# LayerNorm after Gelu: from one ScalarE and two GpSimd passes to two VectorE passes

**Trace summary.** One profiled execution on the slowest core, in us unless ns is written; L12 is line 12 of the kernel. 1 busy time (PEld: TensorE's weight loads), 2 busy tenths in 40 slices (PEclk: granted clock), 3 DMA queues, 4 the chain that ended last, 5 costly groups with the idle time before them and its releaser, 6 DMA issues.

```text
span 1162.7 us, 14202 instructions
## 1 busy us (share of the span) xinstructions
PE 910.2 (78%) x4360; PEld 665.7 (57%) x4360; DVE 812.4 (70%) x1730; ACT 563.7 (48%) x1399; POOL 463.6 (40%) x390
## 2 busy tenths in 40 slices
PE   4898799989999999974435556777760499999988
PEld 2556578777877787752214334445430377777676
DVE  7784866788677753246773577999979766666554
ACT  3242555565655565673443342222215566666653
POOL 0104645465455634004453116666643154554200
PEclk9999899999999999995555678999975599999999
DMA  5100010101000003013000002000002000000001
GB/s 202 38 0 28 1 36 20 37 1 55 14 24 14 24 1 141 1 47 142 1 0 1 28 0 73 14 14 14 9 0 82 1 6 6 8 8 1 1 1 36
DMA packets 16077, 32.73 MB, mean 28 GB/s; under 512 B 6032, under 2 KB 9360, under 8 KB 14992
## 3 DMA queue, kind: packets, MB, share of 16 engines
q1 hardware_dynamic: 16016, 31.98, 8.2%
HBM read 30.93 MB, written 1.05 MB: 27 GB/s over the span
## 4 chain that ended last, share of the span: by engine, by line
PE 52%; DVE 17%; issue 13%; POOL 10%; ACT 6%; ACTq 1%; DVEq 1%; POOLq 0%; DMA 0%; SPq 0%
PE ps L1628 9%; PE ps L1904 4%; PE ps L1658 4%; PE ps L1621 4%; PE ps L1685 3%; PE ps L1643 3%; PE ps L1939 3%; PE ps L1993 3%; POOL ish L633 2%; POOL iq L637 2%; PE ps L1662 2%; PE ps L1701 2%; PE ps L1672 2%; DVE acc L1498 2%; PE ps L1912 2%
## 5 line engine op out<-in xcount | busy, mean ns | idle before, releaser
L1467 DVE SCALAR_TENSOR_TENSOR acc<-rl,iw,acc 128x128 f32<-128x128 f32 (+1 forms) x128 | 112.1, 933 | 2.1 <-ACT rl L972 2.1
L1628 PE MATMUL ps<-yhi,whi 128*128 128x512 f32 x192 | 90.3, 471 | 20.4 <-DVEq L1159 10.4
L972 ACT ACTIVATE rl<-ps 128x384 f32<-128x384 f32 x64 | 31.3, 490 | 114.2 <-PE ps L1867 113.3
L1628 PE MATMUL ps<-yhi,wlo 128*128 128x512 f32 x192 | 77.9, 406 | 0.0
L1628 PE MATMUL ps<-ylo,whi 128*128 128x512 f32 x192 | 77.8, 405 | 0.0
L670 POOL TENSOR_TENSOR ish<-ish,tabs 128x512 f32<-128x512 f32 x28 | 35.5, 1270 | 89.8 <-DVE ish L1537 89.8
L540 POOL TENSOR_TENSOR rshq<-rshq,tabqs 128x512 f32<-128x512 f32 x16 | 20.5, 1284 | 119.6 <-DVE rshq L1158 119.6
L633 POOL TENSOR_TENSOR ish<-ish,tabs 128x512 f32<-128x512 f32 x36 | 46.6, 1295 | 49.6 <-DVE ish L1458 49.6
L511 POOL TENSOR_TENSOR nf<-nf,nb 128x256 f32<-128x256 f32 x24 | 22.8, 951 | 104.6 <-DVE db L1115 104.6
L1643 PE MATMUL ps<-wo,ot 128*128 128x256 f32 x256 | 60.6, 380 | 0.7 <-ACT ot L760 0.7
L1176 DVE TENSOR_REDUCE negma<-ps 128x2 f32<-128x512 f32 x32 | 22.0, 688 | 51.5 <-PE ps L1662 51.5
(11 more groups left out here) (327 smaller groups left out, 2910.1 us busy)
## 6 DMA issues: line engine op xcount, KB each, us to landing
wst<-in_wset SPq DMA_DIRECT2D x16, 384.0 KB, 3.1
hw<-in_hw SPq DMA_DIRECT2D x1, 4608.0 KB, 14.1
ust<-in_w SPq DMA_DIRECT2D x3, 1024.0 KB, 5.4
wvst<-in_wv SPq DMA_DIRECT2D x4, 512.0 KB, 3.8
wo<-in_wo SPq DMA_DIRECT2D x8, 256.0 KB, 2.7
wtern<-in_w SPq DMA_DIRECT2D x2, 1024.0 KB, 5.8
wi<-in_wi SPq DMA_DIRECT2D x16, 128.0 KB, 2.0
kt<-in_kt SPq DMA_DIRECT2D x4, 256.0 KB, 4.3
```

Of the source, the lines that this page charges most:

```text
L1467: dve.scalar_tensor_tensor(acc[:, tt, 0:width], rl[s][:, cols], wcol, acc[:, tt, 0:width], ALU.mult, ALU.add).then_inc(i_acc, 1)
L1628: last = pe.matmul(out_[:, :], wt[x][:, c, mt * P:(mt + 1) * P], yt[:, c, w * HALF:(w + 1) * HALF], start=(m == 0), stop=(m == 5))
```

**Timings so far.**

| | before |
|---|---|
| median of three runs (lowest to highest) | 1164.37 us (1164.37 to 1164.43) |
| the profiled execution's own time | 1164.49 us |
| its span in the profile | 1162.7 us |
| TensorE (PE) busy | 910.2 us, 78% |
| VectorE (DVE) busy | 812.4 us, 70% |
| ScalarE (ACT) busy | 563.7 us, 48% |
| GpSimd (POOL) busy | 463.6 us, 40% |
| stretch of the eight tiles | about 517 to 644 us of the span |

**Task.**

```python
def _L0_ffn_ref(x, w1, b1, gamma, beta, w2, b2):
    B, S, D, F = (4, 256, 256, 1024)
    EPS = 1e-05
    def activation_quant(x):
        scale = 127.0 / jnp.clip(jnp.max(jnp.abs(x), axis=-1, keepdims=True), EPS, None)
        return jnp.clip(jnp.round(x * scale), -128.0, 127.0) / scale
    ...
    def layernorm(x, gamma, beta):
        mu = jnp.mean(x, axis=-1, keepdims=True)
        var = jnp.var(x, axis=-1, keepdims=True)
        return (x - mu) * jax.lax.rsqrt(var + EPS) * gamma + beta
    h = bitlinear(x, w1, b1)
    h = jax.nn.gelu(h, approximate=False)
    h = layernorm(h, gamma, beta)
    return bitlinear(h, w2, b2)
```

**Patch.** VectorE does the normalization in two scalar-tensor-tensor operations on the Gelu row: (h - mean) * gamma, and then that times rstd, plus beta. The ScalarE pass, the two GpSimd passes and the product of mean and rstd are gone. The first operation does not need the rstd; the second waits for it. GpSimd's sum of the residual and b2 (`xb`), which was ordered behind VectorE through the passes that are gone, now waits for a semaphore (`e_x2`) of the last reader of its buffer.

```diff
@@ GpSimd, steps @@
                 if on(2):
-
+                    if on(4):
+                        gp.wait_ge(e_x2, t - 3)
                     gp.tensor_tensor(xb[x][:, :], pick(xtok, t - 2, slice(0, C)), b2b[:, :], ALU.add).then_inc(e_xb, 1)
-                if on(1):
-                    gp.wait_ge(e_z, t)
-                    ch.step(gp.tensor_tensor(hb[1 - x][:, :], hb[1 - x][:, :], gamb[:, :], ALU.mult))
-                    gp.tensor_tensor(hb[1 - x][:, :], hb[1 - x][:, :], betb[:, :], ALU.add).then_inc(e_beta, 1)
@@ ScalarE, steps @@
-                if on(1):
-
-                    act.wait_ge(e_nm, t)
-                    act.activation(hb[1 - x][:, :], hb[1 - x][:, :], ACT.Identity, bias=sm[1 - x][:, 10:11],
-                                   scale=sm[1 - x][:, 9:10]).then_inc(e_z, 1)
@@ VectorE, steps @@
                     dve.scalar_tensor_tensor(pick(xtok, t - 3, slice(0, C)), ffn2[o][:, 0:C], sm[o][:, 19:20], xb[o][:, :],
-                                             ALU.mult, ALU.add)
+                                             ALU.mult, ALU.add).then_inc(e_x2, 1)
                 if on(1):
+                    ch.step(dve.scalar_tensor_tensor(hb[o][:, :], hb[o][:, :], sm[o][:, 6:7], gamb[:, :], ALU.subtract, ALU.mult))
                     dve.wait_ge(e_rstd, t)
-                    dve.tensor_scalar(sm[o][:, 10:11], sm[o][:, 6:7], sm[o][:, 9:10], -1.0, ALU.mult, ALU.mult).then_inc(e_nm, 1)
+                    dve.scalar_tensor_tensor(hb[o][:, :], hb[o][:, :], sm[o][:, 9:10], betb[:, :], ALU.mult, ALU.add).then_inc(e_beta, 1)
                 if on(2):
                     dve.wait_ge(e_beta, t - 1)
                     quant_scale(hb[x][:, :], sm[x], 16, e_scale2)
...
-            skewed(dve, steps, ch, 2 * 10)
+            skewed(dve, steps, ch, 2 * 11)
```

More of the change, by code:

```diff
@@ L296, in adaln_block @@
             "weight_abs", "weight_total", "weight_scale", "weight_rounded", "weight_ternary"))
-        e_sig, e_scale, e_qm, e_q, e_qt, e_qtc, e_h, e_hb, e_gelu, e_ve, e_rstd, e_nm, e_z, e_beta = (sem("e_" + n) for n in (
+        e_sig, e_scale, e_qm, e_q, e_qt, e_qtc, e_h, e_hb, e_gelu, e_ve, e_rstd, e_x2, e_beta = (sem("e_" + n) for n in (
             "sig", "scale", "scaled", "quant", "turned", "turned_copied", "h", "h_biased", "gelu", "variance", "rstd",
-            "mean_rstd", "normed", "affine"))
+            "x2", "affine"))
         e_scale2, e_qm2, e_q2, e_qt2, e_qtc2, e_y2, e_xb = (sem("e2_" + n) for n in (
@@ L590, in steps @@
                 if on(2):
+                    if on(4):
+                        gp.wait_ge(e_x2, t - 3)
                     gp.tensor_tensor(xb[x][:, :], pick(xtok, t - 2, slice(0, C)), b2b[:, :], ALU.add).then_inc(e_xb, 1)
-                if on(1):
-                    gp.wait_ge(e_z, t)
-                    ch.step(gp.tensor_tensor(hb[1 - x][:, :], hb[1 - x][:, :], gamb[:, :], ALU.mult))
-                    gp.tensor_tensor(hb[1 - x][:, :], hb[1 - x][:, :], betb[:, :], ALU.add).then_inc(e_beta, 1)
-            skewed(gp, steps, ch, 2)
+            skewed(gp, steps)
             gp.wait_ge(f_w, 1)
```

**Predicted.** The prediction took VectorE's program order to set the pace of the row tiles, at about 13 us each. Its step terms summed to +7.6 us at most, +1.8 without collisions; it took +5.5, hence 1170.0 us, range 1165.5 to 1173.0.

**Outcome.** New time over old: 1.0062, so slower.

| | before | changed |
|---|---|---|
| median (lowest to highest) | 1164.37 us (1161.85 to 1164.43, 4 runs) | 1170.51 us (1170.23 to 1172.51, 4 runs) |
| ratio to before, 95% interval | | 1.0062, 1.0043 to 1.0080 |
| profiled execution: time, span | 1164.49 us, 1162.7 us | 1172.51 us, 1170.7 us |
| stretch of the eight tiles, first gate to the next stage's first gate | 127.17 us | 135.10 us |
| VectorE busy | 812.4 us | 815.4 us |

The kernel is slower by 0.6%. VectorE's total hides what happened: it gained two passes in each step and lost most of that again in time in which it had been held up (within the stretch it was busy for 80.57 us, against 76.41 us before).

The account below looks back on a forecast made before the run.

Parts of the forecast that it names:

- the relief: VectorE operations no longer held up by GpSimd passes: 2.0 us (gated multiply) plus 0.8 us (last rounding) in a full step.
- the passes: Two VectorE passes of 1,024 elements ahead of the absolute maximum: 1.2 us each, less the product L1386 (0.21 us).
- the three middle steps: Row-tile steps where the whole 2.0 + 0.8 us counts against the added passes: -0.6 us together.
- Where the relief stops: Latent-product steps: the next Gelu waits for rounding and TensorE's products, gated multiply off the path; last steps have no gated multiply.
- step 3: Third row-tile step, with latent products: +1.8 us, the added passes less the rounding's 0.8 us.
- steps 7 and 8: Last row-tile steps, without a gated multiply: +3.6 us together.
- the first two steps: Row-tile steps one and two: +2.8 us, with the rstd also delayed behind the first pass.
- the collision: Second VectorE pass, reading two SBUF operands, loses some 0.6 us beside GpSimd's sum of L592 (0.72 us).
- the discount for it: Whole-kernel change taken as +5.5 us, between +7.6 us at most and +1.8 us with no collisions.
- the most: Sum over the row-tile steps: +7.6 us at most.
- Its other end: Sum over the row-tile steps with no collisions with GpSimd's small operations: +1.8 us.
- The rival: Passes never collide, relief reaches the path in latent-product steps too, about 2 us each: near 1161 us; faster 0.10.

Follow-up runs that it names:

- second: The changed kernel run again with no edit, beside the kernel before: 1171.6 us (7 runs), ratio 1.0067 to the kernel before.

**Why the prediction was right, and which of its terms were off.**

**The main cause.** VectorE's program order sets the pace of the eight row tiles, and the change put two passes over 1,024 columns into that order, 1.28 us each and up to 1.83 us beside a GpSimd operation. It took two GpSimd passes away that were off the path but held up VectorE operations on it. Without these GpSimd passes and with nothing in their place, the kernel before fell from 1164.47 to 1150.58 us and its stretch of tiles from 127.17 to 114.80 us: the relief is worth 12.4 us. From there the full changed kernel (135.10 us) adds 20.3 us, the price of the two passes. The balance is +7.9 us in the stretch, and +6.1 us (first series, 1164.37 to 1170.51 us) and +7.1 us (second, 1164.47 to 1171.6 us) in the time. That the length of the passes is most of the price was shown directly: over 128 columns instead of 1,024 the changed kernel took 1157.04 us, 14.6 us less than the 1171.6 us beside it (in the stretch 14.6 us too). Collisions of the passes with GpSimd's residual sum are some 2.6 us of the price: with that sum moved away the stretch was 131.08 us, 4.0 us shorter, and 1.4 of these 4.0 us came from TensorE's clock.

TensorE's clock differed between the profiles in the last 22 us of the stretch, where nothing of the change is on the path. Without these 22 us the relief is 11.6 us, the price 19.7 us and the balance +8.1 us.

**The relief was sized right where it reaches the path.** The prediction took 2.0 us from the gated multiply, which opens the next tile, and 0.8 us from the rounding ahead of the second product, in each full step. Without the GpSimd passes the three middle steps (4 to 6), which have no latent products, fell from about 12.96 to 10.10 us, by 2.82 to 2.88 us each. The mechanism fits the Trainium skill, "SBUF — State Buffer", section "Who interferes with whom": a VectorE instruction contends with GpSimd when it runs in a two-port mode, or when it has two inputs in SBUF and the GpSimd instruction reads SBUF, and on Trainium2 a reduction never does. The traces agree: the gated multiply (two inputs in SBUF) went from 2.44 to 0.42 us and the rounding from 1.52 to 0.69 us, while the reduction of 1,024 columns stayed at 1.21 us in all profiles, also beside GpSimd's residual sum. That the rounding runs in a two-port mode is not shown by a trace.

**Where the relief stops was right.** The prediction said that in steps with latent products the next Gelu waits behind the rounding, TensorE's products and ScalarE's copies, so that only the rounding's 0.8 us count, and that the last two steps have no gated multiply. Without the GpSimd passes these steps (2, 3, 7, 8) fell by 1.15, 0.53, 0.84 and 1.24 us, not by 2.8 us. The rounding gave 0.82 us in the first three and 0.47 us in step 8. The rest is not relief of VectorE: in step 2 the power -1/2 no longer waited 0.3 us behind a GpSimd pass, in step 3 the latent products took 1.97 us instead of 1.68 us at a lower TensorE clock, and in step 8 the clock gave 0.8 us.

This is why the sum is positive: in the three middle steps the change cost nothing (-0.32 us together, -0.6 predicted), in step 3 it cost 1.88 us (+1.8 predicted; 0.3 us of it are the slower latent products), in steps 7 and 8 together 3.13 us (+3.6 predicted).

**Mis-sized: the first two steps.** +2.8 us was predicted for both together, 3.39 us measured (2.04 and 1.35 us). How the prediction came to its figure it does not say, so which term was short stays open; one candidate can be ruled out as relief. In step 1 a GpSimd pass held up a small rounding of VectorE (L1368, 1.21 us instead of 0.28 us), and 0.9 us were expected from taking the GpSimd passes away alone. The timeline of the kernel before shows that this rounding was not on the path:

```profile
531.58 1.21 DVE L1368 TENSOR_SCALAR yq<-y 128x256 bf16<-128x256 f32 x1
531.70 1.06 ACT L893 ACTIVATE hb<-hb 128x1024 f32<-128x1024 f32 x1 [1.05 <-DVE hb L1363]
...
532.79 1.29 DVE L1372 BATCH_NORM_STATS2 sm<-hb 128x6 f32<-128x512 f32 x2
```

The variance that follows needs the Gelu, which ends at 532.76 us as well; without the GpSimd passes step 1 took 6.67 us, as before (6.66 us). So nothing was given back in step 1.

**Mis-sized: the passes, the collision, and the discount for it.** The prediction put 1.2 us on each pass and some 0.6 us on a collision of the second pass with the residual sum, less 0.21 us for the product that is gone. These add up to +2.8 us ahead of the rounding, not to the +2.6 us that it went on with. A pass measured 1.28 us; the sum met either pass, and cost 0.35 us on the second or 0.55 us on the first. The slip cost little: from the variance to the rounding, step 5 grew by 2.56 us and step 6 by 2.83 us.

The collision came in every step in which there is a sum beside the passes, so the stretch's +7.9 us are even above the +7.6 us that the prediction gave as the most. Its other end, +1.8 us without collisions, does not follow from its terms: 0.6 us less in each of seven steps leaves +3.4 us. With the sum moved away the stretch was 3.9 us longer than before, or 5.5 us without the last 22 us in which TensorE's clock differed. The +5.5 us that the prediction took lay between two ends that were both too low. That 1170.0 us came within 0.5 us of the measured 1170.51 us is luck: in the six profiles the part outside the stretch took from 1032.8 to 1036.6 us, and the two kernels' first profiles differ by 8.0 us in time.

**The rival fell.** As the strongest way to the other side the prediction named passes that never collide, together with relief of about 2 us per step that reaches the path in the steps with latent products, for a time near 1161 us. With the residual sum moved away no pass collides, and the kernel still took 1167.33 us, a ratio of 1.0037 to before (1.0017 to 1.0058); and without the GpSimd passes those steps fell by 0.5 to 1.2 us only.

**What to carry to other kernels.**

Before work is moved from an idle engine to the one whose order sets the pace, list what the idle engine's work holds up there, and ask for each item whether it lies on the path in this step; an operation that is long beside a GpSimd pass and short elsewhere is the sign. The length of what is moved counts in every step, the relief only in those where nothing else ends last. A small GpSimd operation that starts with such a pass cost the same here whether the pass was wide or narrow (0.55 and 0.56 us on the first pass, 0.35 and 0.34 us on the second); starting it beside work of ScalarE gave that back.

**What the runs showed of the hardware.**

GpSimd's power -1/2 on 128 x 1 elements took 0.55 us where VectorE's operation beside it had one input in SBUF, and 1.45 and 1.53 us in the two steps where a VectorE pass with two SBUF inputs had begun just before: the holding up goes both ways. The same page of the Trainium skill, section "SBUF: two separate sides", says that whichever of the two starts first has the port pair for the whole instruction. These two rows agree: in step 2 the pass began at 533.72 us and ended at 534.99 us, and the power, begun at 533.89 us, ended at 535.42 us, 0.43 us behind it. The residual sum agrees where it began 0.12 to 0.24 us behind the first pass: it took 1.62 to 1.74 us instead of 0.72 us (steps 3, 5 and 7). Where it began 0.02 or 0.03 us behind (steps 4 and 6), the order in the profile says the opposite of what happened: the sum took its 0.72 us and the pass 1.82 and 1.83 us.

TensorE's clock moved the times of some stretches in which neither the work nor its order differs. In step 3 the latent products took 1.68 us in the kernel before, at a granted clock of 0.65, and 1.97 us in the changed kernel, at 0.50, which is the lower level of 1.2 GHz throughout. The end of the stretch, from the transposes of step 8 on, holds the same 96 matmuls in each profile. It took 22.8 us before (clock 0.59, TensorE busy for 17.3 us), 22.6 us in the changed kernel (0.60, 17.1 us), 22.7 us with narrow passes (0.60, 17.2 us), 22.0 us without the GpSimd passes (0.61, 16.6 us) and 21.2 us with the residual sum moved (0.69, 15.5 us).

So the clock gave part of the gain in the run with the residual sum moved. In its last 7.1 us of the stretch the granted clock was 0.76, against 0.58 in the last 8.1 us of the changed kernel, which is more time at the upper level of 2.4 GHz and less at 1.2 GHz. TensorE had been busy for 10.34 of the 14.14 us ahead of it, and for 10.92 of 14.50 us in the changed kernel; why the clock differed was not tried.

```profile
626.06:640.20 14.14, 10.34 (x64) 8.51 (x64) 2.73 (x7) 4.97 (x7) 0.00 (x0) 0.66 0.00 0
640.20:647.30 7.10, 5.18 (x32) 2.90 (x32) 0.57 (x2) 2.24 (x4) 0.05 (x1) 0.76 0.01 2
```

These are the windows of that run: start and end, length, then busy us and instructions of TensorE, its weight loads, VectorE, ScalarE and GpSimd, then the granted clock, DMA share and GB/s. The same work took 14.50 and 8.1 us in the changed kernel, with granted clocks of 0.61 and 0.58.
